# Layer 3: second transforms, mode mixing and inverse in another order, the inverse on row groups

**Profiler page.** How to read it: one execution, slowest core, us unless ns; L and a number is a source line. 1 busy time by engine, 2 the same in 40 slices (tenths; PEclk the granted TensorE clock), 3 DMA queues, 4 the chain that set the end, 5 groups by cost and what they waited for, 6 DMA issues and landing times. The chain is left out here.

```text
span 1003.1 us, 11823 instructions; the slowest of 8 cores (984.6 to 1003.1 us)
## 1 busy us (share of the span) xinstructions
PE 839.8 (84%) x4204; PEld 642.1 (64%) x4204; DVE 677.1 (68%) x963; ACT 350.7 (35%) x519; POOL 314.3 (31%) x197
## 2 busy tenths in 40 slices
PE   0467799899954999999999999696899978988793
PEld 0455599898942788887788788485344426874561
DVE  3789978968435858888998753412599961156664
ACT  3478848849007433122212112112211113423430
POOL 0000000000000000776878780120578850023456
PEclk9999999999967899999999999899699987757766
DMA  8000000000081100000000001130435722010005
GB/s 186 0 1 1 1 2 1 1 1 1 1 177 35 33 0 1 1 1 0 1 1 1 1 2 63 39 113 0 129 87 178 78 46 108 1 35 1 1 1 167
DMA packets 32842, 37.44 MB, mean 37 GB/s; under 512 B 10673, under 2 KB 28305, under 8 KB 31154
## 3 DMA queue, kind: packets, MB, share of 16 engines
q1 hardware_dynamic: 30866, 36.22, 14.6%
q10 hardware_dynamic: 1920, 0.48, 0.3%
HBM read 26.30 MB, written 4.19 MB: 30 GB/s over the span
## 5 line engine op out<-in xcount | busy, mean ns | idle before, releaser
L1060 POOL TENSOR_TENSOR lines<-lines,PRE 128x1024 f32<-128x1024 f32 x64 | 157.8, 2465 | 122.1 <-DVE PRE L1161 115.8
L221 DVE TENSOR_TENSOR a_D<-a_iota,a_COORD 128x1024 f32<-128x1024 f32 x96 | 117.4, 1225 | 17.9 <-PE a_P L389 17.9
L314 ACT ACTIVATE a_D<-a_D 128x1024 f32<-128x1024 f32 x96 | 105.3, 1097 | 49.9 <-DVE a_D L221 49.7
L389 PE MATMUL a_P<-a_D 128*128 128x128 f32 x768 | 99.6, 282 | 25.6 <-DVE a_D L539 22.8
L389 PEld LDWEIGHTS a_P<-a_D 128*128 128x128 f32 x768 | 91.9, 193 | 40.5 <-DVE a_D L539 34.2
L1054 POOL MEMSET lines<- 128x1152 f32 x2 | 2.1, 1057 | 321.2 <-POOLq L58 321.2
L1161 DVE SCALAR_TENSOR_TENSOR PRE<-b_P,b_b3m,b_Y 128x1024 f32<-128x1024 f32 x64 | 81.8, 1282 | 29.2 <-PE b_P L1038 27.5
L944 PE MATMUL b_P<-b_G,b_W0P 128*128 128x512 f32 x288 | 92.8, 409 | 6.1 <-ACT b_W0P L849 6.1
L1740 DVE TENSOR_TENSOR WP<-d_P,g_G 128x512 f32<-128x512 f32 x144 | 90.7, 684 | 4.5 <-PE d_P L1678 3.5
L1038 PE MATMUL b_P<-b_G,b_W3P 128*128 128x512 f32 x288 | 91.0, 397 | 0.5 <-DVE PRE L1161 0.5
L1004 PE MATMUL b_P<-b_G,b_WFP 128*128 128x512 f32 x288 | 91.2, 398 | 0.0
(11 more groups left out here) (304 smaller groups left out, 1317.2 us busy)
## 6 DMA issues: line engine op xcount, KB each, us to landing
WP<-in_w_pairs_dram SPq DMA_DIRECT2D x4, 2080.0 KB, 8.5
a_D<-in_x_dram SPq DMA_DIRECT2D x8, 512.0 KB, 13.2
lines<-in_x_dram SPq DMA_DIRECT2D x8, 512.0 KB, 14.3
lines<-lines SPq DMA_DIRECT2D x128, 32.0 KB, 4.0
out_dram<-lines SPq DMA_DIRECT2D x4, 1024.0 KB, 5.2
WP<-in_pairs_dram SPq DMA_DIRECT2D x8, 384.0 KB, 5.8
g_WT<-WP SPq DMA_DIRECT2D x24, 72.0 KB, 3.7
PRE<-in_pairs_dram SPq DMA_DIRECT2D x4, 384.0 KB, 4.5
```

Of the source, the lines that this page charges most:

```text
L221: return nc.vector.tensor_tensor(D[:, g % UN], bc(iota[:, :].unsqueeze(1).unsqueeze(1), [128, 2, GR, 128]), bc(COORD[:, :, at:at + GR].uns ...
L314: nc.scalar.activation(flat(g), flat(g), ACT.Abs).then_inc(abs_ready, 1)
L389: mm = nc.tensor.matmul(P[:, ROWS[g % 4], 128 * r:128 * r + 128], D[:, g % UN, 0, r, :], D[:, g % UN, 1, r, :], start=True, stop=True)
L1060: nc.gpsimd.tensor_tensor(pair(T, p), pair(T, p), PROD[:, (p * ADDS + t - 1) % NS], ALU.add).then_inc(added, 1)
```

**Old kernel.**

- measured, three runs: 999.49 us (993.37 to 1003.35)
- profiled execution: 1004.89 us; slowest core (7) 1003.1 us, fastest (2) 984.6 us
- granted TensorE clock, share of full: 0.909 on core 7, 0.940 on cores 0 and 2
- layer 3 on core 7: about 838 to 1003.1 us
- busy in 838 to 1003.1 us: PE 131.1, DVE 84.3, ACT 53.9, POOL 58.0 us
- granted clock 838-873, 873-883, 883-893, 903-913 us: 0.80, 0.61, 0.50, 0.77
- one second transform (914.90 to 917.3 us): 1.36 + 1.24 us of matmuls
- last add ends, core 7: 994.97 us

**Reference program.**

```python
cos_part = dht2(x)                                # two 128x128 cas matrices, 64 channels
sin_part = dht2(flip(x))
phase = arctan2(sin_part, cos_part)
out_dht[:, :, :16, :16]  = compl_mul2d(cos_part[:, :, :16, :16],  weights1)   # channels mixed, per mode
out_dht[:, :, -16:, :16] = compl_mul2d(cos_part[:, :, -16:, :16], weights2)
y = idht2(out_dht)
return y * cos(phase)                             # cos_part / sqrt(cos_part^2 + sin_part^2)
```

**Patch.** The diff of the kernel, cut to its core. The queues of all engines are reordered: two mixes and two selects per second transform, from the third one on; the rows of the mix are kept (`keep_own`, in three buffers where there were two) ahead of the reciprocal of the same step; the root of the step before stands ahead of the squares of this one. Sum, root, reciprocal share one of four buffers (`SS`); they had two sets of three. The centring is done in two halves, the first after eight groups. `inverse2` works in four rounds of four groups: each of eight matmuls of 256 columns, on a quarter of the rows (32 partitions) each, where there were four of 512 columns on all 128 rows; the constant `cblk` is a quarter as long. x is added in blocks of four groups (three before), and stored in eight parts (four before).

```diff
-    NS = 3
-    NQ = 4
+    NSC = 2
+    NSS = 4
+    NO = 3
+    NQ = 8
...
-    FREE = (6, 7, 0, 1)
+    FREE = (6, 0)
+    UPTO = (NG,) * NG
+    SUMS = 0
+    MIXES = 2
     NB = 9
-    SLOTS = 11
+    ROUNDS = (9, 11, 13, 15)
...
-            return i in (13, 15)
+            return i in (14, 15)
...
             def second(i):
-                if i == 0:
-                    gate(pe, first_ev, 2 * NG, passed)
-                    gate(pe, centred, 3, passed)
+                gate(pe, centred, 2 if i < NG // 2 else 4, passed)
...
-            def inverse2(i):
...
-                if i >= 4:
-                    gate(pe, turned, i - 3, passed)
-                nc.tensor.matmul(P[:, FREE[i % 4], :], IV[:, i // 2, :], cblk[:, i % 2, :], start=True, stop=True).then_inc(inv2_done, 1)
-
+            def inverse2(r):
+
+                if r == 0:
                     pe.wait_ge(const_loaded, 16)
                     gate(pe, inv1_ev, 2, passed)
+                else:
+                    gate(pe, turned, 4 * r, passed)
+                for j in (2 * r, 2 * r + 1):
+                    for n in range(4):
+                        part = slice(32 * n, 32 * n + 32)
+                        mm = nc.tensor.matmul(P[:, FREE[n // 2] + n % 2, 256 * (j % 2):256 * (j % 2) + 256], IV[part, j, :], cblk[part, :],
+                                              start=True, stop=True)
+                mm.then_inc(inv2_done, 1)
...
-            for i in range(SLOTS):
                 second(i)
...
+                if MIXES <= i <= MIXES + 4:
+                    for q in range(2 * (i - MIXES), 2 * (i - MIXES) + 2):
+                        if q >= 2:
+                            select(q - 2)
+                    for q in range(2 * (i - MIXES), min(NB, 2 * (i - MIXES) + 2)):
+                        mix(q)
+                if i == MIXES + 5:
+                    select(NB - 1)
+                if i == MIXES + 6:
+                    inverse1()
+                if i in ROUNDS:
+                    inverse2(ROUNDS.index(i))
...
             def square(i):
                 act.wait_ge(second_done, i + 1)
...
+                if i >= NSC:
+                    act.wait_ge(square_sums, i - NSC + 1)
...
+                if i >= NSS:
+                    act.wait_ge(ratio_ready, i - NSS + 1)
+                nc.scalar.activation(SS[:, i % NSS], P[:, 4 + i % 2, :], ACT.Square).then_inc(sin_sq, 1)
...
                 if i >= 1:
                     root(i - 1)
-                if i == SLOTS + 1:
+                square(i)
+                if i == MIXES + 7:
...
+            def centre(h):
+
+                c = slice(C // 2 * h, C // 2 * h + C // 2)
+                dve.wait_ge(first_ev, NG * h + NG)
+                for t in (GY, SIN):
+                    v.tensor_tensor(t[:, c, 0], t[:, c, 0], MB[:, c], ALU.add).then_inc(centred, 1)
...
             for i in range(NG):
-                if i >= 1:
...
+                if i == SUMS + 1:
+                    spread(0)
+                if i == SUMS + 2:
+                    spread(1)
+                if MIXES < i <= MIXES + 4:
+                    keep_own(2 * (i - MIXES - 1))
+                    keep_own(2 * (i - MIXES - 1) + 1)
+                if i == MIXES + 5:
+                    keep_own(NB - 1)
+                if 1 <= i < NG - 1:
                     invert(i - 1)
...
+                if i == MIXES + 6:
                     unfold()
...
+                if i in ROUNDS and i < NG - 1:
+                    for j in range(4 * ROUNDS.index(i), 4 * ROUNDS.index(i) + 4):
                         finish(j)
+            invert(NG - 2)
+            finish(NG - 4)
             invert(NG - 1)
-            for j in range(3 * (NG - SLOTS - 2), NG):
+            for j in range(NG - 3, NG):
                 finish(j)
...
                 add_squares(i)
                 if i >= 2:
                     ratio(i - 2)
-                if i > SLOTS + 2:
-                    for j in range(3 * (i - SLOTS - 3), 3 * (i - SLOTS - 3) + 3):
+                if i - 1 in ROUNDS:
+                    for j in range(added, added + 4):
                         if not by_vector(j):
                             add_x(j)
-                    added = 3 * (i - SLOTS - 3) + 3
+                    added += 4
```

More of the change, by code:

```diff
@@ L1822, in layer3 @@
         XM = sb("XM", [128, 2, HM + 1, NM, 2])
-        LATE = sb("LATE", [128, 3, CG * W])
+        OWN = sb("OWN", [128, NO, CG * W])
         EARLY = PRE[:, 0:6 * CG * W].rearrange("p (n w) -> p n w", n=6)
-        SC, SS, RT = EARLY[:, 0:NS], EARLY[:, NS:2 * NS], LATE
+        SC, SS = EARLY[:, 0:NSC], EARLY[:, NSC:NSC + NSS]
         first_half = T1[:, 0].rearrange("p f s c -> p (f s c)")
@@ L1831, in layer3 @@
         IV = first_half[:, 0:NG // 2 * W].rearrange("p (j y) -> p j y", j=NG // 2)
[L1832 to L1837, removed]
+        OF = second_half[0:NF, 0:C * NM].rearrange("p (c g) -> p c g", c=C)
+        cblk = sb("cblk", [128, 2 * W])
+        BROAD = sb("BROAD", [128, 256])
+        ones, spread_mean, MB = BROAD[0:C, 0:128], BROAD[0:C, 128:128 + C], BROAD[:, 192:192 + C]
         P = ctx.enter_context(nc.psum_tensor("f_P", [128, 8, 512], F32))
@@ L1945, in mix @@
                     gate(pe, sums_ev, 8, passed)
-                if q == 2:
-                    gate(pe, first_ev, 2 * NG, passed)
                 if q >= 3:
@@ L1963, in select @@
                 gate(pe, own_ready, q + 1, passed)
-                nc.tensor.matmul(P[:, 1, 0:wide], SEL[:, q], OWN[:, q % 2, 0:wide], start=q == 0, stop=q == NB - 1,
+                nc.tensor.matmul(P[:, 1, 0:wide], SEL[:, q], OWN[:, q % NO, 0:wide], start=q == 0, stop=q == NB - 1,
                                  ).then_inc(selected, 1)
@@ L1973, in inverse1 @@
                         mm.then_inc(inv1_done, 1)
-            def inverse2(i):
-                if i == 0:
+            def inverse2(r):
+                if r == 0:
                     pe.wait_ge(const_loaded, 16)
-                gate(pe, inv1_ev, i // 8 + 1, passed)
-                if i == 1:
                     gate(pe, inv1_ev, 2, passed)
-                if i >= 4:
-                    gate(pe, turned, i - 3, passed)
-                nc.tensor.matmul(P[:, FREE[i % 4], :], IV[:, i // 2, :], cblk[:, i % 2, :], start=True, stop=True).then_inc(inv2_done, 1)
@@ L1985, in _ @@
-            for i in range(NG):
[L1986 to L1996, removed]
@@ new lines, in _ @@
+            firsts = 0
+            for i in range(NG):
+                while firsts < UPTO[i]:
+                    first(firsts)
+                    if firsts == 2:
+                        pe.wait_ge(sum_ready, 1)
+                        nc.tensor.matmul(P[:, 5, 0:1], gsum[:, :], st[:, 0:1], start=True, stop=True).then_inc(mean_ready, 1)
+                    if firsts == 4:
+                        pe.wait_ge(ones_ready, 1)
+                        pe.wait_ge(diagonal, 1)
+                        nc.tensor.matmul(P[:, 4, 0:C], ones, spread_mean, start=True, stop=True).then_inc(means_done, 1)
+                    if firsts == 5:
+                        pe.wait_ge(sq_ready, 1)
+                        nc.tensor.matmul(P[:, 5, 1:2], gsum[:, :], st[:, 2:3], start=True, stop=True).then_inc(var_ready, 1)
+                    firsts += 1
@@ L1998, in _ @@
                 second(i)
-                if i == 0:
+                if i == SUMS:
                     gate(pe, rows_ev, NG, passed)
+                    gate(pe, centred, 5, passed)
                     sums(0)
-                elif i == 1:
+                if i == SUMS + 1:
                     sums(1)
[L2004 to L2016, removed]
+                if MIXES <= i <= MIXES + 4:
[4 more added lines that the diff above has]
+                        mix(q)
@@ L2027, in square @@
                 act.wait_ge(second_done, i + 1)
[L2028 to L2033, removed]
+                if i >= NSC:
+                    act.wait_ge(square_sums, i - NSC + 1)
+                nc.scalar.activation(SC[:, i % NSC], P[:, 2 + i % 2, :], ACT.Square).then_inc(cos_sq, 1)
                 nc.scalar.activation(group(GY, i), P[:, 2 + i % 2, :], ACT.Identity, bias=tiny).then_inc(cos_read, 1)
-                nc.scalar.activation(SS[:, i % NS], P[:, 4 + i % 2, :], ACT.Square).then_inc(sin_sq, 1)
+                if i >= NSS:
+                    act.wait_ge(ratio_ready, i - NSS + 1)
+                nc.scalar.activation(SS[:, i % NSS], P[:, 4 + i % 2, :], ACT.Square).then_inc(sin_sq, 1)
             def root(i):
                 act.wait_ge(square_sums, i + 1)
-                if i >= NS:
-                    act.wait_ge(ratio_ready, i - NS + 1)
-                nc.scalar.activation(RT[:, i % NS], SS[:, i % NS], ACT.Sqrt, bias=tiny_square).then_inc(root_ready, 1)
+                nc.scalar.activation(SS[:, i % NSS], SS[:, i % NSS], ACT.Sqrt, bias=tiny_square).then_inc(root_ready, 1)
+            act.wait_ge(tiny_ready, 2)
+            evicted = 0
```

(71 more changed lines are left out.)

**Predicted.** In layer 3 TensorE was taken to bound mixing, and VectorE's and GpSimd's queue of reciprocals, ratios and adds the end. Gains 2 + 6.5 + 15 less 12 make 11.5 us off 999.5 us: 988 us, range 980 to 997.

**Effect.** The kernel now needs 1.2% less time.

| | before | changed |
|---|---|---|
| median, first chip, 13 runs each | 995.74 us | 984.57 us |
| ratio | | 0.9878, interval 0.9841 to 0.9915 |
| another chip, 7 and 4 runs | 996.82 us | 984.05 us, ratio 0.9898 (0.9849 to 0.9946) |
| spans of the cores in the profile | 984.6 to 1003.1 us | 973.1 to 980.8 us |

A forecast was written before the change was run, and what follows sets the result against it.

The forecast's parts named there:

- Head, 2.0 us: Start of layer 3: TensorE's idle time before the first second transform goes, as the first half is centred early; 2.0 us less.
- Mixing, 6.5 us less: Transforms 2 to 7: TensorE stays full with rows kept ahead of reciprocals; of 13.6 us of waits some 7 stay.
- Inverse, 15 us less: Inverse rounds on four row groups cost about what a mix costs; of 20.1 us about 15 fall away.
- 12 us given back: From transform 9 on GpSimd binds with 36 us of adds, ratios and sums of squares; 12 us of the inverse's gain lost.
- Tail behind the last add, unchanged: Behind the last add: the 8.1 us for the last 1 MB hardly shrinks, as the last two half-size stores leave nearly together.
- The feared case: Row groups run one after another, clock stays at half through mixing, TensorE binds everywhere: 1004 us; slower by over 1%: chance 0.06.

**Why the prediction came out as it did.**

The forecast was 988 us against 999.5 us, 11.5 us less, in a range of 980 to 997 us. Measured were 984.57 us against 995.74 us: 11.2 us less, ratio 0.9878. The direction and the size held. The sum was 2.0 (head) + 6.5 (mixing) + 15 (inverse) - 12 (GpSimd's queue), with the tail unchanged. All but the first term missed in size or in what they were booked for.

The main cause is the order of VectorE's queue. VectorE has to form a row of the mix before TensorE can select it, and before the change that row stood behind a 3.35 us reciprocal, which had itself to wait for ScalarE's root. On a core at the full clock TensorE lost 2.55 us at every other select and ran on behind. With only that order turned around in the kernel before, the kernel took 983.21 us, ratio 0.9890 (0.9847 to 0.9934); the whole change beside it on the same chip took 984.05 us, ratio 0.9898. With only that order turned back in the changed kernel, mixing took 44.7 us instead of 34.9, and the layer, from its first transform to the end of a core at the full clock, 152.9 us instead of 143.0, against 153.6 us before; ScalarE's new order, the root ahead of the squares, was still in place then, and it was absent in the other run, so it is not the cause. A wait there costs more than itself: half of those 9.8 us are TensorE working at a lower granted clock behind the waits (0.88 for 1.00). The Trainium skill, in "PSUM — Partial Sum Buffer", section "Engine vs sequencer instructions", calls the queues of ScalarE, VectorE and GpSimd strict first-in, first-out; the traces agree, as no row was formed ahead of a reciprocal that stood before it.

- **Head, 2.0 us.** TensorE no longer waits ahead of the first second transform. Right: 33.1 to 31.0 us on core 2; with the old centring back the head took 32.4 us. But the term stops at the wait. Of the cores at the full clock in the first transforms, 14 of 16 in kernels with that wait were granted 0.53 to 0.90 right behind it and took 15.1 to 24.6 us to the first mix; without it 28 of 30 were granted 1.00 and took 13.8 or 13.9 us. That the wait causes this is likely and not shown: the run that put it back alone had two such cores, one at 0.89 and one at 1.00.
- **Mixing, 6.5 us less.** This term counted the waits that go when rows are formed ahead of reciprocals. They were sized about right: forecast from 13.6 to some 7 us, measured on core 2 from 16.3 to 8.2. The step that failed is to book the stretch by its waits alone: from the first mix to the first inverse transform it went from 54.1 to 34.9 us. Because two mixes go with each second transform, six of them fall into it and not ten, at 1.9 us each; TensorE was busy 8.7 us less there than with the queue order alone changed (26.7 for 35.4). The other 2.5 us are clock: with the same matmuls core 2 before was busy for 37.9 us. A transform with two mixes and two selects was priced at 7.6 us, from core 7, which ran at a granted clock of 0.71 to 0.81 there; at the full clock it took 5.55 us (893.89 to 899.44 us).
- **Inverse, 15 us less.** TensorE's time for the rounds fell from 16.7 to 6.3 us on core 2, so the four row groups do run beside each other (1.15 us a round at the full clock; 3.62 us with the rounds put on all 128 rows). The step that failed is to book that as time won: with all 128 rows TensorE worked 11.7 us more and the last add came only 2.4 us later, because it waits in that stretch (5.05 us for VectorE ahead of the last round in both). The Trainium skill, in "TensorE: Matmul & The Clock Gate", section "Packing small matmuls — row/col tiling", says that such matmuls run concurrently; the trace agrees.
- **12 us given back.** The forecast let GpSimd's queue, and blocks of four adds ahead of a sum of squares, take back most of the inverse's gain. That a large part comes back was right: the stretches from the first inverse transform to the last add grew by 3.2 + 13.1 = 16.3 us. But it isn't the inverse's gain that is given back. With the mixes moved forward, seven second transforms and not three stand behind the first inverse transform, with their sums and ratios. In the 13.1 us are 8.9 us more work for GpSimd (36.89 for 27.99) and 4.1 us more idle time. With the queue order alone changed and the mixes left where they were, the two stretches stayed at 6.9 and 33.4 us. The blocks of four adds hold GpSimd up little: the holes behind the first two are 1.25 us each. Dearer are a hole of 5.0 us ahead of the first block and one of 11.2 us ahead of the first round: the next second transform stands behind a first inverse transform that waits 8.21 us for the unfolding, and the unfolding stands behind two reciprocals on VectorE, the same fault that the change removed for the rows. With that inverse transform one place later the layer took 138.2 us. No run moved the unfolding ahead of the reciprocals.
- **Tail behind the last add, unchanged.** Wrong: 9.5 to 6.8 us on core 2; over all cores of the two profiles 8.1 to 9.7 us before and 6.8 to 8.1 us after. The output is stored in eight parts now and was in four; no run undid that alone, so the cause stays open.
- **Not slower.** The feared case, half the clock through mixing and row groups one after another, did not come: in the profile of the changed kernel all eight cores were granted 1.00 from the first mix to the last transform ahead of the inverse, and the groups run together.

So the near hit rests on two errors that cancelled, and that is luck. Forecast: 2.0 + 6.5 + (15 - 12). Measured on core 2: 2.1 at the head, 2.9 up to the first mix, 19.2 in mixing, -16.3 around and behind the inverse, 2.7 behind the last add, in all 10.6. Up to the first inverse transform I was 15.6 us too low (22.1 for 6.5), from there to the last add 19.3 us too high (-16.3 for +3).

What the rest of the change brings beside the queue order is seen on cores at the full clock: the kernel before with that order alone took 139.1 us for the layer on its quickest core, the whole change 143.0 us. The rest gains 8.1 us in mixing (43.0 to 34.9), 1.7 at the head and 2.7 behind the last add, and loses 0.2 us up to the first mix and 3.1 and 13.1 us around and behind the inverse. In time the two are equal, because the slowest core counts: with the order alone the eight cores took 139.1 to 147.6 us for the layer, three of them 24.5 us and more to the first mix at a granted clock of 0.53, and with the whole change 142.8 to 144.9 us. So the rest of the change costs 3.9 us on the quickest core and shortens the layer on the others that fell to a lower clock, most likely by the wait at the head that it removes. Open stays what takes some cores to a granted 0.81 already in the first transforms: of the 13 runs of the changed kernel four still had a core at 985 us or more, with a granted clock of 0.917 or less.

**What to carry to other kernels.**

Look behind which operation the small one stands that the bottleneck engine waits for, and swap the two before redesigning the stage; here two lines moved gave as much as the whole change. Then look for the same fault further on, as in the unfolding here. Moving work of one chain forward moves another's back: count what the engine that ends last has left at each mark, since a first inverse transform that starts 24 us sooner is worth only what that engine can use. Price steps by a core whose clock the new kernel will have, and check each credited saving for whether that engine waits there.

**What the runs showed that I had not expected.**

- On some cores the granted clock was 0.81 through most of the first transforms, with TensorE busy for all of the 10 us from 843 to 853 us and from 853 to 863 us, and 0.50 (1.2 GHz of 2.4) in the sums behind them; on others it was 1.00 in the same code. In both profiles of the changed kernel no core was at the lower clock there. On another chip, where it wasn't run, it was six of eight with late centring, six with the later inverse transform, four with full rows and none with the reciprocal first, so neither the chip nor the head decides it alone. It came in pairs of neighbouring cores: 6 and 7 of the kernel before, 0 to 3 with full rows, all but 2 and 3 with late centring, all but 6 and 7 with the later inverse transform. With late centring such a core needed 37.8 us for the head and 23.6 us to the first mix where another needed 32.4 and 15.1.
- The same add of 128x512 took VectorE 1.62 us before and 0.98 us after (means of two), while GpSimd's adds beside it took 1.34 us each before (mean of the last eight) and 1.70 us after (of the last two). From the timelines of GpSimd and of VectorE, core 2, before:

```profile
964.40 10.71 POOL L2188 TENSOR_TENSOR lines<-lines 128x512 f32<-128x512 f32 x8
```

```profile
965.86 1.58 DVE L2112 TENSOR_TENSOR lines<-lines 128x512 f32<-128x512 f32 x1
```

The changed kernel:

```profile
970.61 3.39 POOL L2204 TENSOR_TENSOR lines<-lines 128x512 f32<-128x512 f32 x2
```

```profile
970.28 0.92 DVE L2125 TENSOR_TENSOR lines<-lines 128x512 f32<-128x512 f32 x1
```
